# Building a graph's dense adjacency: one-hot counts copied straight to their place instead of added, and edge rows scattered to DRAM from an earlier point

## The chip, the cores and the metric

One core of one Trainium2 chip runs the whole program. The metric is device time in microseconds (us) of one execution; the kernel's times are 2628.9, 2630.4 and 2630.48 us, median 2630.4.

Engines are named as in the profile: PE is TensorE (PEld its weight loads), DVE is VectorE, ACT is ScalarE, POOL is GpSimd, SP is the engine whose queue issues most DMAs.

## What is computed

A graph has 3125 nodes of 64 features and 53,125 directed edges (50,000 drawn ones and one loop per node), sorted by destination. Four graph networks follow one another on the same edges, with residuals and norms between them:

```python
h = relu(layernorm(x))
x = x + sage(sage(h))        # agg = segment_sum(h[src], dst) / deg; h @ W_self + agg @ W_neigh + b, twice
h = relu(layernorm(x))
x = x + relu(agg(h) @ W_l + h @ W_r + b)
h = relu(layernorm(x))
x = x + cheb(h)              # three depths; segment_sum(w * h[src], dst), w from degrees, loops excluded
h = relu(layernorm(x))
for l in range(5):           # L3
    h2 = leaky(h @ W1[l] + b1[l]) @ W2[l] + b2[l]
    e = leaky(edge_attr @ We1[l] + be1[l]) @ We2[l] + be2[l]
    h = layernorm(h + segment_sum(h2[src] * e * dot_scale[l], dst) * res_w[l]) * ln_g[l] + ln_b[l]
x = x + h
```

## The kernel before

All sizes are in nodes of 128-row blocks: NB = 25 blocks, and 416 tiles (TILES) of 128 edges each. The program has these stages.

1. **Keys.** DVE derives, per edge, low and high digits of source and destination, a `key` (source block times SPAN = 12, plus destination minus the tile's first node) and a target row `slot_at` in a DRAM table `slots`; it tests whether each tile's destinations fit a window of 12 nodes, and writes the answer as `spread_i` (the flag, L1419). Every engine reads the flag and branches. The inputs here take the narrow branch, `program(1)`.
2. **Counting** (the adjacency). `adj` is a bf16 matrix in SBUF, 128 x 25 x 3136: for source low digit, source block and destination, the number of edges. For each tile a one-hot of the source's low digit (`hot_low`, 128 x 128) is multiplied by a one-hot of the key (`hot_key`, 128 x 300, `KEYS`); the product holds the counts of 25 source blocks by 12 destinations. POOL builds 7 of 8 `hot_low` (L669), DVE the eighth (L1531) and every `hot_key` (L1533), PE multiplies (L1000) into one of four PSUM banks, ACT copies the product to `counts` in SBUF (L924), and DVE adds it to `adj` at the tile's first node (L1554). Windows of neighbouring tiles overlap, so each add waits for the add before. The work runs in 26 rounds of 16 tiles (`rounds`: the first written out, the others in a hardware loop); DVE loads the 16 first nodes of a round into registers with `values_load_multi_w_load_instructions`. Semaphores: `low_ready`, `key_ready` (one-hots there), `counted` (product), `counts_ready` (copy), `added`.
3. **Dense stages.** Six products with `adj` (`dense_stage`, L1017), interleaved with projections and norms on DVE. In the third, DVE has the out-degrees and raises `diagonal_ready`; POOL takes the loops out of `adj` (L682), and PE waits for that (`loops_off`) before the fourth. When the sixth has used `adj`, DVE raises `adj_free`; SP then loads the last network's weights into `adj`'s memory (L546), and DVE waits for them (`late`) ahead of its first memset on them (L1460).
4. **Slotting**, alongside. SP fills the DRAM table with empty rows (8 DMAs of 1394 KB, L535, from a tile `empty` that POOL clears in `cat`), and loads edge rows in 26 chunks of 16 tiles (L540, L542) into two buffers, each after the scatters of the chunk two before. POOL scatters every tile's 128 rows with an indirect DMA (L686, 416 of them). In POOL's program all `hot_low` come ahead of the first scatter, and removing the loops comes ahead of chunk `DIAGONAL_AT` = 11. In SP's program all chunk loads come ahead of the wait for `adj_free` and the weights.
5. **Five layers over slots** (`bucket_edges`, L1211 to L1274 on PE), with gathers and scatters as one-hot products.

`adj`'s memory is also used by stage 1, so its 25 blocks are zeroed in two parts: 14 early by ACT, and after `slots_ready` 5 by DVE (L1527) and 6 by ACT (L905), the last of them after `lows_out` (the DMA L531).

Of the kernel before, what the change touches and what calls it, by code (L numbers as in the profile page):

```python
# [7 lines left out]
P = 128  # L8
# [19 lines left out]
OUTS = 8  # L28
# [19 lines left out]
DIAGONAL_AT = 11  # L48
FILLS = 8
SHARE = 8  # L50
# [3 lines left out]
def gnn_program(nc, x, src_t, dst_t, dst_r, attr_t, attr_rows, w_self1, w_neigh1, b_1, w_self2, w_neigh2, b_2,  # L54
# [6 lines left out]
    with ctx:  # L61
# [3 lines left out]
        def sem(name):  # L65
            return ctx.enter_context(nc.semaphore(name))
# [24 lines left out]
        def carve(shape, dt=f32):  # L91
# [168 lines left out]
        edge_keys = parts[:, :, :].rearrange("p b d -> p (b d)")[:, 0:6 * TILES].bitcast(f32)\  # L260
            .rearrange("p (k t) -> p k t", k=3)
        key = edge_keys[:, 0, :]
        src_low = edge_keys[:, 1, :]
        first_i = edge_keys[:, 2, :].bitcast(i32)

# [57 lines left out]
        low_in = sem("low_in")  # L323
        lows_seen = sem("lows_seen")
# [3 lines left out]
        counts_ready = sem("counts_ready")  # L328
# [143 lines left out]
        def _(sp):  # L472
# [13 lines left out]

            def program(wide):
# [42 lines left out]
            def narrow():  # L530
                sp.dma_start(lows_kept_in, lows[:, :, :]).then_inc(lows_out, 16)  # L531
                sp.wait_ge(filled, 2)
                by_slot = slots.rearrange("(s t) w -> s t w", t=SLOTTED)
                for k in range(FILLS):
                    sp.dma_start(by_slot[:, k * (SLOTTED // FILLS):(k + 1) * (SLOTTED // FILLS), :], empty)\  # L535
                      .then_inc(slots_empty, 16)
# [60 lines left out]
        def _(pool):  # L597
# [51 lines left out]
            nc.gpsimd.tensor_copy(ident_b[:, :], ident[:, :]).then_inc(rank_consts, 1)  # L649
            nc.gpsimd.memset(empty, 0.0).then_inc(filled, 1)  # L650
# [3 lines left out]
            def program(wide):  # L654
                if wide == 1:
                    ring = SLOTS * QUAD

                    def lows(i):
                        wait(pool, low_ready, i * (ring - ring // SHARE))
                        nc.gpsimd.tensor_copy(low_slot[:, :], src_low[:, bass.ds(i * ring, ring)]).then_inc(low_in, 1)  # L660
                        pool.wait_ge(low_in, i + 1)
                        for j in range(ring):
                            if j % SHARE == SHARE - 1:
                                continue
                            if j % OUTS == 0:

                                wait(pool, counted, i * ring + (j - ring + OUTS))
                                pool.sem_inc(lows_seen, 1)
# [660 lines left out]
        def _(v):  # L1329
# [108 lines left out]
            def program(wide):  # L1438
# [82 lines left out]
                def count_edges():  # L1521
# [14 lines left out]
                    for j in range(ahead):  # L1536
                        hot_keys(0, j)
# [518 lines left out]
```

## Time and profile before

| what | us |
|---|---|
| median of three executions | 2630.4 |
| the profiled execution | 2629.29 |
| its span (first to last instruction) | 2627.4 |
| counting, first `hot_key` to last add | 69.8 to 351.0 |
| dense stages and norms up to DVE's wait for the late weights | 351 to 872 |
| that wait on DVE | 34.0 |
| last scatter ends | 926.3 |
| five layers, first product of them to the end | from 938 |

Times in the rows count from the span's start. A duration is one instruction's from its start until its result is out; where two of an engine overlap, starts lie closer together than a duration. "xN" joins N instructions of a kind into one row; their length is then from the first's start to the last's end. "[0.27 <-ACT X L924]" means that the engine was idle for 0.27 us and that the named instruction released it; "issue" means that no wait in the profile explains the idle time. `X` in the rows stands for X1's memory too, `turned_rows` holds `hot_low`, `parts` the keys, and most tiles of stage 1 and of the last layers lie in `adj`.

### The profile page before, as it was taken

The numbers are of one execution on the slowest core, as the hardware profiler recorded it, in microseconds if no ns is written. First come the engines' busy times: TensorE is split into PE (matmuls) and PEld (weight loads), VectorE is DVE, ScalarE is ACT, GpSimd is POOL, SyncE is SP. The second block draws the span as 40 slices with busy tenths as digits, with TensorE's granted clock in tenths as the row PEclk, the third lists the DMA queues.
The fourth block names the chain that finished last, engine by engine and source line by source line (L and its number), as shares of the span: only waits on it lengthen the run. The fifth ranks groups of instructions, "written<-read, shape, count | busy, mean of one in ns | idle before, by whom it ended". The sixth has DMA issues, their size and how long they took to land.

```text
span 2627.4 us, 62621 instructions
## 1 busy us (share of the span) xinstructions
PE 2059.5 (78%) x23082; PEld 1622.1 (62%) x23082; DVE 1893.9 (72%) x3331; ACT 1105.2 (42%) x1935; POOL 1648.2 (63%) x1792
## 2 busy tenths in 40 slices
PE   2566668796778167877786899969997899969995
PEld 0111147795778145656565688848886688848884
DVE  8888887764433378888887677767776677767776
ACT  4566631111110133333333566646664566646663
POOL 2788887767777735555554377727775477727774
PEclk9999998897889589999998899989998899979997
DMA  3300002111111222323232143413443244414441
GB/s 113 111 0 0 0 15 31 27 24 20 26 26 26 44 80 85 96 85 96 85 96 101 58 132 128 131 60 122 134 134 101 70 134 134 130 48 129 132 134 55
DMA packets 229815, 207.04 MB, mean 79 GB/s; under 512 B 135891, under 2 KB 144339, under 8 KB 228539
## 3 DMA queue, kind: packets, MB, share of 16 engines
q1 hardware_dynamic: 216251, 196.33, 24.9%
q0 software_dynamic: 13312, 7.27, 1.3%
q8 instruction: 168, 2.75, 0.4%
q14 instruction: 84, 0.69, 0.1%
HBM read 151.39 MB, written 52.13 MB: 77 GB/s over the span
## 4 chain that ended last, share of the span: by engine, by line
PE 52%; DVE 21%; issue 10%; POOL 10%; ACT 4%; DVEq 2%; SPq 1%; DMA 0%; ACTq 0%; POOLq 0%
PE e_ps L1219 14%; PE agg_ps L1235 10%; PE agg_ps L1254 10%; POOL slots L686 8%; PE z_ps L1211 8%; PE agg_ps L1017 5%; DVE adj L1852 2%; DVE adj L1842 2%; DVE X L1533 2%; DVE adj L1824 2%; DVE adj L1831 2%; PE z_ps L1274 1%; PE e_ps L1126 1%; PE agg_ps L1000 1%; ACT X L924 1%
## 5 line engine op out<-in xcount | busy, mean ns | idle before, releaser
L715 POOL TENSOR_TENSOR adj<-adj 128x512 f32<-128x512 f32 x410 | 449.7, 1097 | 392.7 <-ACT adj L870 378.2
L720 POOL TENSOR_TENSOR adj<-adj 128x512 bf16<-128x512 f32 x410 | 446.6, 1089 | 303.5 <-ACT adj L876 303.5
L686 POOL DMA_INDIRECT slots<-staged,slot_at x416 | 425.9, 1024 | 130.9 <-issue 130.9
L1219 PE MATMUL e_ps<-adj 128*128 128x128 f32 x3280 | 468.9, 287 | 23.9 <-DVE adj L1831 23.9
L1815 DVE TENSOR_TENSOR adj<-e_ps,adj 128x512 f32<-128x512 f32 x410 | 283.4, 691 | 246.9 <-PE e_ps L1219 244.6
L870 ACT ACTIVATE adj<-adj 128x512 bf16<-128x512 f32 x410 | 258.3, 630 | 470.9 <-DVE adj L1824 470.9
L1219 PEld LDWEIGHTS e_ps<-adj 128*128 128x128 f32 x3280 | 410.0, 197 | 68.6 <-DVE adj L1831 68.6
L1254 PEld LDWEIGHTS agg_ps<-adj 128*128 128x128 fp8e4 x3280 | 276.4, 101 | 201.5 <-issue 187.1
L1831 DVE SCALAR_TENSOR_TENSOR adj<-adj 128x512 f32<-128x512 f32 x410 | 369.1, 900 | 36.8 <-ACT adj L863 36.7
L1017 PE MATMUL agg_ps<-parts,adj 128*128 128x194 bf16 (+1 forms) x3750 | 336.3, 252 | 66.5 <-ACT parts L953 66.5
L1254 PE MATMUL agg_ps<-adj 128*128 128x192 bf16 x3280 | 362.5, 254 | 26.8 <-POOL adj L720 26.8
L1235 PE MATMUL agg_ps<-adj 128*128 128x64 bf16 x9840 | 377.3, 193 | 0.0
L1017 PEld LDWEIGHTS agg_ps<-parts,adj 128*128 128x128 bf16 (+1 forms) x3750 | 329.0, 100 | 69.7 <-ACT parts L953 67.6
L1235 PEld LDWEIGHTS agg_ps<-adj 128*128 128x128 fp8e4 x9840 | 362.8, 98 | 3.8
L876 ACT ACTIVATE adj<-adj 128x512 bf16<-128x512 f32 x410 | 258.3, 630 | 253.2 <-POOL adj L715 248.0
L1211 PE MATMUL z_ps<-adj 64*128 64x512 f32 (+1 forms) x820 | 295.8, 674 | 8.3 <-DVE adj L1952 7.6
L863 ACT ACTIVATE adj<-z_ps,adj 128x512 f32<-128x512 f32 x410 | 275.2, 672 | 34.1 <-PE z_ps L1211 34.1
L1824 DVE TENSOR_TENSOR adj<-agg_ps,adj 128x512 f32<-128x512 f32 x410 | 278.9, 680 | 3.1 <-PE agg_ps L1235 2.9
L1000 PE MATMUL agg_ps<-X,turned_rows 128*128 128x300 bf16 x416 | 175.0, 429 | 124.7 <-DVE X L1533 104.2
L669 POOL TENSOR_SCALAR turned_rows<-iota_low,low_slot 128x128 bf16<-128x128 f16 x364 | 233.2, 657 | 46.2 <-PE agg_ps L1000 44.9
L924 ACT ACTIVATE X<-agg_ps 128x300 bf16<-128x300 f32 x416 | 172.2, 420 | 109.4 <-PE agg_ps L1000 96.5
L1000 PEld LDWEIGHTS agg_ps<-X,turned_rows 128*128 128x128 bf16 x416 | 43.5, 105 | 256.0 <-DVE X L1533 192.2
(227 smaller groups left out, 1933.6 us busy)
## 6 DMA issues: line engine op xcount, KB each, us to landing
adj<-turned_attr SPq DMA_DIRECT2D x164, 256.0 KB, 3.0
adj<-hot_sources SPq DMA_DIRECT2D x164, 256.0 KB, 3.5
adj<-hot_targets_in SPq DMA_DIRECT2D x164, 256.0 KB, 2.7
slots<-cat SPq DMA_DIRECT2D x8, 1394.0 KB, 15.0
adj<-slots SPq DMA_DIRECT2D x41, 272.0 KB, 3.2
turned_attr<-adj SPq DMA_DIRECT2D x41, 256.0 KB, 3.4
hot_sources<-adj SPq DMA_DIRECT2D x41, 256.0 KB, 2.0
hot_targets_in<-adj SPq DMA_DIRECT2D x41, 256.0 KB, 2.0
```

The source lines that it names most:

```text
L686: nc.gpsimd.indirect_dma_start(out=slots, out_offset=bass.IndirectOffsetOnAxis(ap=slot_at[:, t:t + 1], axis=0), in_=staged[:, k % 2, j, :] ...
L715: nc.gpsimd.tensor_tensor(rest_u[:, u % 2, :, :], msg_u[:, u % 2, :, :], parts_u[:, u % 3, :, 0, :], ALU.subtract).then_inc(rest_done, 1)
L720: nc.gpsimd.tensor_tensor(parts_u[:, u % 3, :, 2, :], rest_u[:, u % 2, :, :], parts_u[:, u % 3, :, 1, :], ALU.subtract).then_inc(low_done, 1)
L863: nc.scalar.activation(y_u[:, n % 2, :], z_ps[:, z_bank(n), :], ACT.Identity, bias=BE1[:, l:l + 1]).then_inc(y_done, 1)
L1017: last = nc.tensor.matmul(agg_ps[0:m, at:at + PW], adj[:, c, lo:lo + m], parts[:, c, :], start=c == 0, stop=c == NB - 1)
L1211: nc.tensor.matmul(z_ps[:, z_bank(n), :], W1Z[rows_of, l, u % 2, :, :], attr_u[rows_of, q % RING, :], start=True, stop=True).then_inc(z_do ...
L1219: last = nc.tensor.matmul(e_ps[:, n % 2, j * P:(j + 1) * P], act_u[:, n % 2, j * P:(j + 1) * P], WE2[:, l, :, :], start=True, stop=True)
L1235: last = nc.tensor.matmul(g_ps[:, n % 2, k, :], hot_src[:, q % RING * 2 + u % 2, k, :], Hp[:, b, r, :], start=r == 0, stop=r == 2)
L1254: last = nc.tensor.matmul(sums_ps[:, at % 2, :], hot_dst[:, q % RING * 2 + u % 2, k, :], parts_u[:, n % 3, k, :, :], start=first, stop=ends)
L1815: V.tensor_tensor(e_u[:, n % 2, :, :], e_ps[:, n % 2, :].rearrange("p (k d) -> p k d", d=D), bc(BE2[:, l, :], 1, UNIT), ALU.add).then_inc( ...
L1824: V.tensor_tensor(msg_u[:, n % 2, :, :], g_ps[:, n % 2, :, :], e_u[:, n % 2, :, :], ALU.mult)\
L1831: V.scalar_tensor_tensor(act_u[:, n % 2, :], y_u[:, n % 2, :], 0.1, y_u[:, n % 2, :], ALU.mult, ALU.max).then_inc(act_done, 1)
```

## The change

- `adj` is no longer added to. ACT copies each product from PSUM directly to its place in `adj`, in order, and waits for its own copy before; DVE's adds and `counts` go. ACT now loads the 16 first nodes of a round.
- A copy overwrites what the tile before wrote from the new tile's first node on. That is zero, save where both tiles share that node. So PE makes a second product per tile: the `hot_low` of the tile before by the key columns of the shared node (25 columns, one per source block), accumulated on column 0 of each block. Where nothing is shared the columns are taken from a zero area, `no_carry`. DVE works the places out in eight instructions behind the flag (`carry_i`), PE loads 16 of them per round into registers.
- DVE builds `hot_low` for eight tiles in one `tensor_tensor` of 128 x 1024, POOL builds none. `hot_key` has eight places in place of four.
- POOL goes from the flag straight to the scatters; `DIAGONAL_AT` is 16.
- SP issues the eight fills of `slots` behind the first weights, ahead of the branch.

```diff
-DIAGONAL_AT = 11
+DIAGONAL_AT = 16
-SHARE = 8
+BATCH = 8
+NO_CARRY = BATCH * KEYS
...
-        hot_key = both[:, 0:4 * KEYS].rearrange("p (s k) -> p s k", s=4)
-        counts = both[:, 4 * KEYS:8 * KEYS].rearrange("p (s k) -> p s k", s=4)
+        hot_key = both[:, 0:BATCH * KEYS].rearrange("p (s k) -> p s k", s=BATCH)
+        no_carry = both[:, NO_CARRY:NO_CARRY + KEYS]
...
@@ SP, behind the first weights (in narrow() before, behind lows_kept_in)
+            sp.wait_ge(filled, 2)
+            for k in range(FILLS):
+                sp.dma_start(by_slot[:, k * (SLOTTED // FILLS):(k + 1) * (SLOTTED // FILLS), :], empty)\
+                  .then_inc(slots_empty, 16)
@@ POOL
+            nc.gpsimd.iota(slot_of.rearrange("p (r s) -> p r s", s=BATCH), [[0, TILES // BATCH], [KEYS, BATCH]], ...)
...
-                    rounds(pool, lows, True)
@@ ACT
                 def copy_counts(i):
-                    for j in range(SLOTS):
-                        act.wait_ge(counted, i * SLOTS + (j + 1))
-                        wait(act, added, i * SLOTS + (j - SLOTS + 1))
-                        nc.scalar.activation(counts[:, j, :], agg_ps[:, j * BANK:j * BANK + KEYS], ACT.Copy)\
-                          .then_inc(counts_ready, 1)
+                    ring = SLOTS * QUAD
+                    _, first = nc.values_load_multi_w_load_instructions(first_i[...], engines=[act.engine], ...)
+                    for j in range(ring):
+                        at = j % SLOTS * BANK
+                        act.wait_ge(counted, i * ring + (j + 1))
+                        wait(act, added, i * ring + j)
+                        nc.scalar.activation(adj[:, :, bass.ds(first[j], SPAN)],
+                                             agg_ps[:, at:at + KEYS].rearrange("p (c n) -> p c n", n=SPAN), ACT.Copy)\
+                          .then_inc(added, 1)
+                act.wait_ge(adj_zero, NB)
+                rounds(act, copy_counts, True)
@@ PE, count_edges
+                    _, carry = nc.values_load_multi_w_load_instructions(carry_i[...], engines=[pe.engine], ...)
                     for j in range(ring):
-                        if j % SHARE == SHARE - 1:
-                            pe.wait_ge(key_ready, i * ring + (j + 1))
-                        else:
-                            pe.wait_ge(low_ready, i * (ring - ring // SHARE) + (j - j // SHARE + 1))
+                        if j % BATCH == 0:
+                            pe.wait_ge(low_ready, i * (ring // BATCH) + (j // BATCH + 1))
                         pe.wait_ge(key_ready, i * ring + (j + 1))
-                        wait(pe, counts_ready, i * ring + (j - SLOTS + 1))
-                        nc.tensor.matmul(..., hot_low[:, j, :], hot_key[:, j % 4, :], start=True, stop=True)
+                        wait(pe, added, i * ring + (j - SLOTS + 1))
+                        last = nc.tensor.matmul(to, hot_low[:, j, :], hot_key[:, j % BATCH, :], start=True, stop=True)
+                        if not starts:
+                            of = both[:, bass.ds(carry[j], KEYS)].rearrange("p (c n) -> p c n", n=SPAN)[:, :, 0]
+                            last = nc.tensor.matmul(to.rearrange("p (c n) -> p c n", n=SPAN)[:, :, 0],
+                                                    hot_low[:, (j - 1) % ring, :], of,
+                                                    start=False, stop=True, skip_group_check=True)
+                        last.then_inc(counted, 1)
@@ DVE, behind the flag
+            link(V.tensor_tensor(cmp[:, :], last_node[:, :], first_node[:, :], ALU.subtract))
+            link(V.tensor_tensor(cmp[:, :], cmp[:, :], slot_of[:, :], ALU.add))
+            link(V.tensor_scalar(cmp[:, :], cmp[:, :], float(NO_CARRY), None, ALU.subtract))
+            link(V.tensor_tensor(window_f[:, 1:TILES], last_node[:, 0:TILES - 1], first_node[:, 1:TILES], ALU.is_equal))
+            link(V.tensor_tensor(cmp[:, 0:TILES - 1], cmp[:, 0:TILES - 1], window_f[:, 1:TILES], ALU.mult))
+            link(V.tensor_scalar(carry_i[:, 1:TILES], cmp[:, 0:TILES - 1], float(NO_CARRY), None, ALU.add))
+            link(V.memset(carry_i[:, 0:1], NO_CARRY))
+            link(V.memset(no_carry, 0.0))
+            v.sem_inc(carry_ready, 1)
@@ DVE, count_edges (hot_keys and tiles with the adds go)
+                    def hot(i):
+                        for j in range(ring):
+                            if j % BATCH == 0:
+                                wait(v, counted, i * ring + (j - BATCH + 1))
+                                V.tensor_tensor(hot_low[:, j:j + BATCH, :], bc(iota_low[:, :], 1, BATCH),
+                                                bc(src_low[:, bass.ds(i * ring + j, BATCH)], 2, P), ALU.is_equal)\
+                                 .then_inc(low_ready, 1)
+                            wait(v, counted, i * ring + (j - BATCH + 2))
+                            V.tensor_scalar(hot_key[:, j % BATCH, :], iota_key[:, :], key[:, bass.ds(i * ring + j, 1)],
+                                            None, ALU.is_equal).then_inc(key_ready, 1)
+                    rounds(v, hot, True)
```

## Rows read from the trace of the kernel before

**Rows 1.** The page's first line.

```profile
span 2627.4 us, 62621 instructions
```

**Rows 2.** Busy time by stretch: engines in the page's order, TensorE clock, DMA share, GB/s.

```profile
69.80:351.00 281.20, 175.03 (x416) 43.50 (x416) 234.67 (x885) 173.22 (x417) 235.49 (x380) 1.00 0.07 20
...
872.00:906.00 34.00, 0.00 (x0) 0.00 (x0) 0.08 (x1) 0.00 (x0) 25.77 (x28) 0.50 0.41 66
```

**Rows 3.** Groups of 69.8 to 351: busy us, mean ns, idle before and its releasers.

```profile
L669 POOL TENSOR_SCALAR turned_rows<-iota_low,low_slot 128x128 bf16<-128x128 f16 x350 | 223.7, 655 | 46.0 <-PE agg_ps L1000 44.9
L1000 PE MATMUL agg_ps<-X,turned_rows 128*128 128x300 bf16 x416 | 175.0, 429 | 124.7 <-DVE X L1533 104.2 <-ACT X L924 6.7 <-POOL turned_rows L669 4.0
L924 ACT ACTIVATE X<-agg_ps 128x300 bf16<-128x300 f32 x416 | 172.2, 420 | 109.4 <-PE agg_ps L1000 96.5 <-DVE adj L1554 2.6
L1554 DVE TENSOR_TENSOR adj<-adj,X 128x300 bf16 x416 | 156.8, 377 | 12.2 <-ACT X L924 6.0
L1533 DVE TENSOR_SCALAR X<-iota_key,parts 128x300 bf16<-128x300 f16 x416 | 128.0, 308 | 34.3 <-issue 29.8 <-PE agg_ps L1000 4.5
L1000 PEld LDWEIGHTS agg_ps<-X,turned_rows 128*128 128x128 bf16 x416 | 43.5, 105 | 256.0 <-DVE X L1533 192.2 <-ACT X L924 34.5 <-issue 27.0
```

**Rows 4.** Waits of 69.8 to 351: total us, times, longest.

```profile
DVE X L1533 <- issue: 29.8, 22, 3.4
...
DVE adj L1554 <- ACT X L924: 6.0, 30, 0.5
```

**Rows 5.** Timeline of counting: start, length, instruction, idle before.

```profile
69.84 0.59 DVE L1533 TENSOR_SCALAR X<-iota_key,parts 128x300 bf16<-128x300 f16 x3
...
70.16 0.91 PE L1000 MATMUL agg_ps<-X,turned_rows 128*128 128x300 bf16 x3 [20.40 <-DVE X L1533]
...
202.45 0.30 DVE L1533 TENSOR_SCALAR X<-iota_key,parts 128x300 bf16<-128x300 f16 x1 [1.25 <-issue]
...
350.12 0.86 DVE L1554 TENSOR_TENSOR adj<-adj,X 128x300 bf16 x2 [0.27 <-ACT X L924]
```

**Rows 6.** A 128 x 1024 one-hot of the first layer: ns least/median/most.

```profile
L1842 DVE TENSOR_TENSOR adj<-iota_lo,adj x82: 1207/1213/1812, 949.1 to 1428.2; 128x1024 fp8e4<-128x1024 f32 x82
```

**Rows 7.** Timeline around the flag.

```profile
37.23 0.59 DVE L1406 TENSOR_TENSOR adj<-adj 128x415 f32<-128x415 f32 x1
...
59.89 8.50 ACT L905 ACTIVATE adj<-zero 128x1568 f32<-128x1568 f32 x6 [37.72 <-DVEq L1434]
```

**Rows 8.** Scatters under other work (timeline), and their group of 603 to 926.

```profile
346.74 0.98 POOL L686 DMA_INDIRECT slots<-staged,slot_at  x1 [0.30 <-issue]
...
354.34 1.64 POOL L686 DMA_INDIRECT slots<-staged,slot_at  x1 [0.30 <-issue]
...
597.27 5.65 DVE L1658 TENSOR_TENSOR cat<-cat,rdeg 128x64 f32<-128x64 f32 x1
...
L686 POOL DMA_INDIRECT slots<-staged,slot_at x240 | 247.3, 1030 | 75.9 <-issue 75.9
```

**Rows 9.** Timeline of SP's queue.

```profile
18.77 0.43 SPq L485 DMA_DIRECT2D bet<-beta  x1
52.73 0.34 SPq L531 DMA_DIRECT2D lows_kept_in<-adj  x1
53.12 8.66 SPq L535 DMA_DIRECT2D slots<-cat  x8
...
82.54 1.88 SPq L540 DMA_DIRECT2D staged<-attr_rows  x1
```

**Rows 10.** Timeline around the loops' removal and the late weights.

```profile
596.86 6.23 POOL L682 TENSOR_TENSOR adj<-adj,X 128x3072 bf16<-128x3072 bf16 x2 [19.42 <-DVEq L1623]
...
846.30 0.42 DVE L1667 TENSOR_TENSOR cat<-e_ps,Bp 128x256 f32<-128x256 f32 x1 [0.19 <-DVE stat L1682]
...
887.89 2.07 SPq L546 DMA_DIRECT2D adj<-w  x2
...
906.03 0.59 DVE L1460 MEMSET adj<- 64x640 f32 x1 [33.95 <-DMA adj<-we]
```

More of the change, by code:

```diff
@@ L27 @@
 PW = 3 * D + 2
-OUTS = 8
 HALF = (NB + 1) // 2
@@ L655, in program @@
                 if wide == 1:
[L656 to L662, printed above, removed]
-                            if j % SHARE == SHARE - 1:
[L664 to L668, printed above, removed]
-                            nc.gpsimd.tensor_scalar(hot_low[:, j, :], iota_low[:, :],
-                                                    low_slot[:, j:j + 1], None, ALU.is_equal)\
-                              .then_inc(low_ready, 1)
-                    rounds(pool, lows, True)
                     pool.wait_ge(slots_ready, 1)
@@ L919, in copy_counts @@
                 def copy_counts(i):
-                    for j in range(SLOTS):
-                        act.wait_ge(counted, i * SLOTS + (j + 1))
-                        wait(act, added, i * SLOTS + (j - SLOTS + 1))
-                        nc.scalar.activation(counts[:, j, :], agg_ps[:, j * BANK:j * BANK + KEYS], ACT.Copy)\
-                          .then_inc(counts_ready, 1)
-                rounds(act, copy_counts, True, TILES // SLOTS)
+                    ring = SLOTS * QUAD
+                    _, first = nc.values_load_multi_w_load_instructions(
+                        first_i[0:1, bass.ds(i * ring, ring)], engines=[act.engine], min_val=0, max_val=NODES - 1,
+                        bass_reorder=False,
+                        skip_runtime_bounds_check_because="the narrow program's tiles begin at real nodes")
+                    for j in range(ring):
[7 more added lines that the diff above has]
+                rounds(act, copy_counts, True)
                 taken_roots = [0]
@@ L1536, in count_edges @@
-                    for j in range(ahead):
-                        hot_keys(0, j)
-                    v.wait_ge(adj_zero, NB)
-                    def tiles(i, last=False):
-                        _, first = nc.values_load_multi_w_load_instructions(
-                            first_i[0:1, bass.ds(i * ring, ring)], engines=[v.engine], min_val=0, max_val=NODES - 1,
-                            bass_reorder=False,
-                            skip_runtime_bounds_check_because="the narrow program's tiles begin at real nodes")
-                        for j in range(ring):
-                            if not last or j + ahead < ring:
-                                wait(v, counted, i * ring + (j + ahead - 3))
-                                hot_keys(i, j + ahead)
-                            if j % 2 == 0:
-                                v.wait_ge(counts_ready, i * ring + (j + 2))
-                            wait(v, added, i * ring + j)
-                            to = adj[:, :, bass.ds(first[j], SPAN)]
-                            V.tensor_tensor(to, to, counts[:, j % SLOTS, :].rearrange("p (c n) -> p c n", n=SPAN),
-                                            ALU.add).then_inc(added, 1)
@@ L1557, in count_edges @@
-                    rounds(v, tiles, True, ROUNDS - 1)
-                    tiles(ROUNDS - 1, last=True)
+                    def hot(i):
+                        for j in range(ring):
+                            if j % BATCH == 0:
[6 more added lines that the diff above has]
+                                            None, ALU.is_equal).then_inc(key_ready, 1)
```

39 lines of the change are left out of this document (17 added, 22 removed).

## The prediction

> **What bounds the kernel now.** The page's first line comes first: the span is 2627.4 us [rows 1], the profiled execution 2629.3, so 1.9 us lie around the span, and the median of the runs is 1.1 us above that execution. The change touches two places, so I read the trace by stretch, not the shares of the whole span.
>
> The first place is counting, 69.8 to 351.0, 281.2 us for 416 tiles, 0.676 us a tile or 10.8 us a round of 16 [rows 2]. Which engine sets it? The groups of this stretch [rows 3] show POOL 223.7 us busy and waiting for PE in between, ACT 172.2, PE 175.0, each waiting mostly for another. DVE is 234.7 us busy, overlaps counted once [rows 2], and of its idle time most (29.8 us) is "issue": once per round it sits about 1.3 us while it loads 16 first nodes into registers [rows 4, 5]. 234.7 + 29.8 leave 17 us of true waiting. DVE is the bound: a key, an add, and an eighth of a `hot_low` for every tile, plus the round's registers.
>
> The second place is behind the dense stages: DVE reaches its first late-weight memset at 872.1 and starts it at 906.0, released by the weights' DMA [rows 10]; nothing but POOL's scatters runs in those 34.0 us [rows 2]. The weights are late since SP issues them from 887.9 on [rows 10], and SP is late since its chunk loads, which stand ahead, wait for scatters that themselves began only when POOL had built its last `hot_low`. DVE raised `adj_free` already at about 846.3 [rows 10]. The last 240 scatters (1.03 us busy plus 0.32 idle, 1.35 each [rows 8]) run from 603 to 926, behind that wait too; but PE comes to the layers' first product only at 936, once DVE has set the weights up, so scatters that end sooner win nothing more there. So the tail is worth 34.0 us and not more.
>
> **The parts of the change.**
>
> *Late weights.* `adj_free` 846.3, plus the present distance from SP's first weight DMA to DVE's start, 906.0 - 887.9 = 18.1 us, gives 864.4, all shifted by what counting gains; DVE wants them at 872.1 by the same shift. 7.7 us to spare: the wait of 34.0 goes, and nothing takes its place, provided SP has left its chunk loop.
>
> *Is SP out in time?* POOL can start its scatters when `slot_at`, the fills and the first chunk are there. The fills are issued from about 19.2 (SP's queue is empty then [rows 9]) and took 53.1 to 82.5, 29.4 us, for issue and transfer together [rows 9]: over at about 48.6, before `lows_kept_in` goes out at 52.7, so neither that nor ACT's last zeroed blocks are delayed. `slots_ready` moves from 59.9 to 63.4 (below). 256 scatters precede the loops' removal; at 1.35 us they end at 409, far ahead of the 596.9 [rows 10] less the gain. They would be late only above 1.90 us each. Behind the removal (603.1 less the gain) come 160 scatters, 215 us: over at 818 less the gain, the chunk loads some 40 us earlier. SP is waiting at `adj_free` when it comes. In the dense stages the scatters only move; the DVE product under POOL's removal (5.65 us for 64 columns [rows 8]) stays as it is.
>
> *Eight instructions behind the flag.* Two-input ones of 416 columns take 0.59 plus 0.03 [rows 7]; four of the eight are such, two have one input, two are small: 3.5 us (5.0 at most). They delay `slots_ready`, DVE's five zeroed blocks and ACT's six (8.5 us from 59.9 [rows 7], now from 63.4, over at 71.9), and so the start of counting, 69.8 to 73.3. Then ACT loads its first registers; the longest such gap on DVE was 3.4 [rows 4]. First copy at 76.7, by when keys and products are there. 6.9 us later than the first key now.
>
> *ACT becomes the pacer.* A copy takes 0.420 us [rows 3], and the next may not start before it is out. Nothing in the trace shows ACT waiting for itself. The nearest row is the end of counting: two DVE adds, each waiting for the one before on `added`, with a register in the address, take 0.86 together [rows 5] where one alone takes 0.42: 0.44 from start to start. The far end is an engine's wait for another with such an address, 0.20 us (6.0 over 30 [rows 4]): 0.62. I take 0.47, near the row that is the same wait on another engine. 416 x 0.47 = 195.5. The destination, 25 pieces of 12 elements, is what DVE's add wrote at its usual rate, so I add nothing for it.
>
> The Trainium skill (ScalarE: Activation LUTs, What ACT_TABLE_LOAD costs) gives an ACTIVATE with immediates 186 ns plus 0.833 ns a column, which is 436 ns for 300 columns, and lets neighbours overlap by some 93 ns. The trace has 420 ns; by the page the copies would sum to 6.7 us more. The overlap is what the copy's wait for itself takes away.
>
> *Registers.* 25 further rounds: DVE stood idle 1.25 us [rows 5] per round, ACT gets the same: 31.3 us. PE loads 16 as well, but it may be four tiles (1.9 us) ahead of ACT and meets its own 1.3 us while ACT has four products left and its own load to come: hidden. Uncovered it would cost up to another 31.
>
> *PE.* Three products in a row started 0.24 us apart [rows 5]: (0.91 - 0.43) / 2, keys being there. A second weight load (0.105 [rows 3]) and 25 columns more are bounded by another 0.24: 0.48 a tile at most if they follow as closely. PE needs less than that if loads hide behind products. I price it at nothing, the copies hiding it; that cover is thin.
>
> *DVE.* A key every 0.15 us (three in 0.59 [rows 5]) to 0.31 [rows 3], 16 of them and two batches of 1024 columns at 1.21 (the nearest row, another output type [rows 6]): 4.8 to 7.4 us a round, against ACT's 16 x 0.47 + 1.25 = 8.8. A batch waits for the tile eight back, and holds up no key that PE needs for another seven tiles, 3.3 us, against some 1.5 us of work. Hidden.
>
> *POOL's 364 `hot_low`* vanish at no gain of their own; they hid behind DVE.
>
> **The sum.** Counting ends at 76.7 + 195.5 + 31.3 = 303.5 in place of 351.0: 47.5. With 34.0 that is 81.5; 2629.3 - 81.5 = 2547.8 for an execution like the profiled one, 1.1 more against the median: **2549**.
>
> **Rivals.**
>
> *Counting keeps most of its time.* Either the copy's wait for itself costs 0.62: 258 + 31, end at 366, a loss of 15 against the 34 won: 2611. Or PE's two products don't overlap: 0.43 + 0.10 + a little over 0.1 is about 0.65, which gives 2624. For it: neither is in the trace. Against: the DVE pair, and the 0.24. A middle of 0.53 a tile gives 2574.
>
> *DVE or POOL hold each other up.* POOL's scatters now run under all of counting. A scatter beside keys took 0.98, one beside a DVE product of two SBUF operands 1.64 [rows 8]. If each batch of `hot_low` in turn stood behind a scatter of 0.98, a round would be 2 x 2.19 + 16 x 0.28 = 8.9 us, just over ACT's 8.8: some 3 us lost. If keys stood behind scatters too, perhaps 1 us a round: 2575. If every scatter before the removal took 1.64 plus 0.30, it would be 1.94 against the 1.90 allowed, 10 us late at the fourth dense stage: 2559. The Trainium skill (SBUF — State Buffer, Who interferes with whom) says that DVE in a two-port mode and GpSimd lock one another out for a whole instruction, while a product of two SBUF inputs contends only with GpSimd's reads. The one scatter beside keys shows no such lock, and the one beside the product was the longer.
>
> *The other side: ACT's copy is slower than DVE's add was.* The change breaks even where a copy costs (351.0 + 34.0 - 76.7 - 31.3) / 416 = 0.666 us. Above that it loses 4.2 us per 0.01. At 0.70, from 24-byte pieces at odd starts written by ACT plus the 0.20 wait, counting ends at 399 and the time is 2644. Against it: DVE wrote the same pieces without a penalty; ACT's price for them isn't in the trace.
>
> *It does not do what it says:* the late weights stay the release, as SP or the scatters are held elsewhere. Only counting's 47.5 would be won: 2583. 7.7 us of slack and a POOL that is idle for 140 us before the removal speak against.
>
> **Chances.** My forecast, 2530 to 2574: 0.60. (2530 is 0.44 a copy and 1.0 us a round: 100 us.) Counting keeps its time, 2575 to 2625: 0.22. Locks: 0.06. Weights still late: 0.04. Slower: 0.08, which is the slower case by over 0.2% (5 us, about what a measurement of this kernel can tell from none); 0.01 of the second case lies within it. Faster: 0.91. The range, which leaves 2 in 10 out, is 2530 to 2600.
>
> **What would show it.** No L1554, and ACT's copies on `adj` 0.45 to 0.50 us apart with a gap of 1.25 each 16: else the ACT term is wrong, and what releases ACT (PE, or nothing) says which rival holds. DVE's registers gap gone. Counting over near 303. The scatters from about 64, with a pause before L682's successor. DVE's first late-weight memset released by DVE itself, weights issued right behind `adj_free`. Everything from the first dense product to there, and the layers, unchanged but for the shift. The prediction is wrong if the copies are over 0.55 us apart or PE's products are.

## Result and the profile after

The changed kernel takes 2601.6 us (median of four runs, 2599.9 to 2601.7), the kernel before 2630.4 (2628.9 to 2631.0): ratio 0.989, 95% interval 0.987 to 0.991. It is 28.9 us faster, where 81.4 were forecast; the time lies 1.6 us above the range. The profiled execution took 2601.7, its span is 2599.9.

The page after, its first line and the chain that ended last:

```profile
span 2599.9 us, 62392 instructions
...
PE 59%; DVE 20%; ACT 10%; issue 7%; ACTq 2%; POOL 2%; DVEq 0%; DMA 0%; SPq 0%; POOLq 0%
PE e_ps L1220 14%; PE agg_ps L1017 12%; PE agg_ps L1236 10%; PE agg_ps L1255 10%; PE z_ps L1212 8%; ACT adj L914 7%; DVE adj L1844 2%; DVE adj L1834 2%; DVE adj L1816 2%; DVE adj L1823 2%; PE e_ps L1127 1%; PE z_ps L1275 1%; DVE outs L1627 1%; ACT adj L868 1%; POOL adj L699 1%
```

The copies (`ACT adj L914`) are in the chain with 7% of the span, and "ACTq", ScalarE's sequencer, appears with 2%: time in which the copy wasn't running and the chain still went through ScalarE.

Counting first, which answers to [rows 2, 3]: the stretch from the first copy to the last one's end (columns as in [rows 2]), and the groups of it.

```profile
76.00:355.10 279.10, 177.39 (x830) 86.42 (x828) 172.02 (x463) 184.46 (x416) 218.91 (x193) 1.00 0.18 24
```

```profile
L914 ACT ACTIVATE adj<-agg_ps 128x300 f32 x416 | 184.5, 444 | 97.5 <-PE agg_ps L998 66.5 <-ACT adj L914 28.1 <-PE agg_ps L995 2.8
L995 PE MATMUL agg_ps<-X,turned_rows 128*128 128x300 bf16 x415 | 164.0, 413 | 99.7 <-ACT adj L914 67.9 <-DVE X L1547 3.1
L1547 DVE TENSOR_SCALAR X<-iota_key,parts 128x300 bf16<-128x300 f16 x412 | 116.2, 312 | 94.7 <-PE agg_ps L998 92.7
L998 PE MATMUL agg_ps<-X,turned_rows 128*128 x415 | 102.9, 248 | 0.0
L1543 DVE TENSOR_TENSOR turned_rows<-iota_low,parts 128x1024 bf16<-128x1024 f16 x51 | 62.3, 1222 | 6.4 <-PE agg_ps L998 5.9
```

Counting ends at 355.1, 4.1 us later than before. ScalarE is 184.5 us busy and 97.5 idle in it. Its timeline across the end of a round, start, length, idle before:

```profile
202.22 0.42 ACT L914 ACTIVATE adj<-agg_ps 128x300 f32 x1 [0.17 <-PE agg_ps L998]
202.81 0.50 ACT L914 ACTIVATE adj<-agg_ps 128x300 f32 x1 [0.17 <-ACT adj L914]
203.48 0.51 ACT L914 ACTIVATE adj<-agg_ps 128x300 f32 x1 [0.17 <-ACT adj L914]
205.08 0.42 ACT L914 ACTIVATE adj<-agg_ps 128x300 f32 x1 [1.09 <-PE agg_ps L998]
```

Inside a round the copies stand 0.59 to 0.68 apart: 0.42 or 0.50 long, with 0.17 idle between them in all but one of 390 gaps (that one is 0.48), whichever instruction the profile names as the releaser. So constant a gap is the sign that the releaser named here doesn't matter. The 97.5 of idle time above are 2.8 ahead of the first copy, 390 gaps that come to 66.0 (0.169 in the mean), and 25 pauses between rounds of 1.15 (28.7). The whole stretch is then 184.5 + 66.0 + 28.7 = 279.2, against 279.1 measured. (The 66.5 in the row is something else: the part of the idle time that ended with PE, pauses among it.)

The second place answers to [rows 8 to 10]. Timeline of POOL's removal of the loops, then of the late weights:

```profile
602.64 6.24 POOL L666 TENSOR_TENSOR adj<-adj,X 128x3072 bf16<-128x3072 bf16 x2 [168.32 <-DVEq L1615]
```

```profile
852.50 1.32 SPq L547 DMA_DIRECT2D adj<-w  x2
...
877.64 0.76 DVE L1916 TENSOR_TENSOR adj<-cat,stat 128x576 f32<-128x576 f32 x1
878.48 0.59 DVE L1470 MEMSET adj<- 64x640 f32 x1
```

POOL waited 168 us for the removal, its 256 scatters long done; SP was free when `adj_free` rose and issued the weights at 852.5; the memset that waited 34.0 us before now starts behind DVE's own instruction. From the end of counting to that memset's place it is 523.3 us (521.1 before). No run isolates these 2.2 us. In the traces of the runs below the same distance lies between 520.6 and 523.6, and with the scatters held back (hold_scatters) it is 523.4, so the early scatters aren't their cause. So: 34.0 won, 4.1 and 2.2 lost, 27.7 in all, and the span is 27.5 shorter.

### The profile page after: what moved, and what is told of

It is laid out like the page before. It is cut to its first block, busy times and chain, and to the rows that moved or that the text cites. A ratio compares the mean times of both kernels' runs of the same rounds, so it can differ in the third digit from the quotient of the medians.

```text
span 2599.9 us, 62392 instructions
## 1 busy us (share of the span) xinstructions
PE 2065.3 (79%) x23497; PEld 1666.0 (64%) x23498; DVE 1835.4 (71%) x2922; ACT 1117.4 (43%) x1936; POOL 1434.9 (55%) x1403
## 4 chain that ended last, share of the span: by engine, by line
PE 59%; DVE 20%; ACT 10%; issue 7%; ACTq 2%; POOL 2%; DVEq 0%; DMA 0%; SPq 0%; POOLq 0%
PE e_ps L1220 14%; PE agg_ps L1017 12%; PE agg_ps L1236 10%; PE agg_ps L1255 10%; PE z_ps L1212 8%; ACT adj L914 7%; DVE adj L1844 2%; DVE adj L1834 2%; DVE adj L1816 2%; DVE adj L1823 2%; PE e_ps L1127 1%; PE z_ps L1275 1%; DVE outs L1627 1%; ACT adj L868 1%; POOL adj L699 1%
## 5 line engine op out<-in xcount | busy, mean ns | idle before, releaser
L704 POOL TENSOR_TENSOR adj<-adj 128x512 bf16<-128x512 f32 x410 | 446.4, 1089 | 303.5 <-ACT adj L860 303.5
L670 POOL DMA_INDIRECT slots<-staged,slot_at x416 | 452.3, 1087 | 184.7 <-issue 130.5
L995 PE MATMUL agg_ps<-X,turned_rows 128*128 128x300 bf16 x416 | 164.2, 413 | 124.1 <-ACT adj L914 67.9
L914 ACT ACTIVATE adj<-agg_ps 128x300 f32 x416 | 184.5, 444 | 97.5 <-PE agg_ps L998 66.5
L1547 DVE TENSOR_SCALAR X<-iota_key,parts 128x300 bf16<-128x300 f16 x416 | 117.1, 312 | 94.7 <-PE agg_ps L998 92.7
```

The source lines that it names most:

```text
L670: nc.gpsimd.indirect_dma_start(out=slots, out_offset=bass.IndirectOffsetOnAxis(ap=slot_at[:, t:t + 1], axis=0), in_=staged[:, k % 2, j, :] ...
L704: nc.gpsimd.tensor_tensor(parts_u[:, u % 3, :, 2, :], rest_u[:, u % 2, :, :], parts_u[:, u % 3, :, 1, :], ALU.subtract).then_inc(low_done, 1)
L914: nc.scalar.activation(adj[:, :, bass.ds(first[j], SPAN)], agg_ps[:, at:at + KEYS].rearrange("p (c n) -> p c n", n=SPAN), ACT.Copy)\
```

## Experiments

Times are medians, beside 2601.6 for the changed kernel; "counting" is from the first copy's start near 76 to the last one's end. The kernel before, measured again beside each group of runs, stood at 2631.4 to 2632.5.

```profile
L451 ACTq EVENT_SEMAPHORE  x415: 17/17/17, 76.4 to 354.6; - x139
```

```profile
L914 ACTq FUSED_REGOPS  x416: 37/37/37, 75.9 to 354.6; - x139
L914 ACT ACTIVATE adj<-agg_ps x416: 420/423/508, 76.0 to 354.7; 128x300 f32 x139
```

In the trace each instruction carries one wait: EVENT_SEMAPHORE the one for `added` (the copy before), FUSED_REGOPS the one for `counted` (the product), the copy none. From the end of a copy it is 0.03 us to the start of the first, 0.055 from there to the second, and 0.083 from there to the next copy: 0.168.

The Trainium skill (Perfetto Trace Analysis, Identifying Dependency Chains) tells the reader to look at an instruction's own text for the semaphores on which it waits; here that shows that the instructions which wait are not the copy.

### 1. static_self: the destination without a register

```diff
-nc.scalar.activation(adj[:, :, bass.ds(first[j], SPAN)],
+nc.scalar.activation(adj[:, :, j * SPAN:(j + 1) * SPAN],
```

> ACT's copies go to sixteen fixed places in the adjacency (tile j of a round to columns 12j to 12j+11) in place of the tile's own; the wait for the copy before and the register loads stay. The adjacency is not built, so later values are meaningless. Theory A, the wait of ACT for its own copy sets counting's pace: the gap between copies stays 0.17 us; only the copies at odd starts get shorter (0.51 to 0.42), counting 279 to about 269 us, total about 2592. Rival B, the register in the address causes the gap: gaps fall to 0.05 or less and counting to about 220 us. Rival C, PE's two products set the pace: counting stays at 279.

Measured: 2552.2 (ratio to before 0.969, 0.967 to 0.972), counting ends at 304.1. Timeline of two rounds:

```profile
75.95 8.11 ACT L914 ACTIVATE adj<-agg_ps 128x300 bf16<-128x300 f32 x16 [2.80 <-PE agg_ps L995]
84.51 8.11 ACT L914 ACTIVATE adj<-agg_ps 128x300 bf16<-128x300 f32 x16 [0.45 <-PE agg_ps L998]
```

Sixteen copies in 8.11 us are (8.11 - 0.42) / 15 = 0.51 apart, all 0.42 long: the gap is 0.09. FUSED_REGOPS is gone; EVENT_SEMAPHORE still waits for `added`, and the copy itself now waits for `counted`. So half of the gap belongs to the register in the address, not to the wait. Neither theory had that: A expected 0.17, B 0.05 or less. Of the 51.0 us that counting is shorter, the gaps are 30.3 (390 x 0.078), the copies 9.3 (all are at even starts now, see 9), and the pauses between rounds, 0.69 in place of 1.15, are 11.4.

### 2. static_free: the wait for itself loosened too

```diff
-wait(act, added, i * ring + j)
+wait(act, added, i * ring + j - 8)
```

on top of static_self.

> As static_self, but a copy waits for the copy eight before, which is always out: ACT no longer waits for itself. The adjacency is not built. Theory A: copies overlap, less than 0.45 us from start to start, counting falls by 55 us or more against static_self, until PE or DVE bounds it (190 to 215 us). Rival C, PE sets the pace: counting stays within 10 us of static_self. Rival D, DVE held by POOL's scatters sets it: the same, with PE released by DVE's keys.

Measured: 2512.1 (0.954, 0.951 to 0.957), counting ends at 263.4.

```profile
75.95 5.35 ACT L914 ACTIVATE adj<-agg_ps 128x300 bf16<-128x300 f32 x16 [2.81 <-PE agg_ps L995]
82.51 5.69 ACT L914 ACTIVATE adj<-agg_ps 128x300 bf16<-128x300 f32 x16 [1.20 <-PE agg_ps L998]
```

In the first round copies are (5.35 - 0.42) / 15 = 0.33 apart, each begun 0.09 us before the one ahead is out (0.08 in the mean of all rounds). The Trainium skill (ScalarE: Activation LUTs, What ACT_TABLE_LOAD costs) says that neighbouring ACTIVATEs overlap by some 93 ns; this trace agrees. The wait for itself costs 0.17 to 0.18 a copy here (0.51 against 0.33 or 0.34), and within a round PE keeps up with 0.33: it has room that the changed kernel doesn't use. Counting is 40.7 us shorter than in static_self and not 55, since the pauses between rounds grew from 0.69 to 1.75. The same with the register kept wasn't tried: windows of neighbouring tiles overlap, and such a kernel races.

### 3. no_second: one product per tile

```diff
-                        if not starts:
+                        if False:
```

The product of the shared nodes is left out, so counts of shared nodes are lost.

> The second product of each tile is left out (shared nodes lose the earlier tile's counts); the rest is as in the changed kernel, PE's register loads too. Theory A: PE is hidden behind the copies, counting changes by under 5 us, total within 5 us of 2601. Rival C, PE sets the pace: counting falls by 30 us or more, total 2570 or less.

Measured: 2602.2 (0.988, 0.986 to 0.991), counting ends at 355.3, copies 444 ns long with gaps of 0.17, as in the changed kernel.

```profile
L914 ACT ACTIVATE adj<-agg_ps 128x300 f32 x416 | 184.8, 444 | 97.4 <-ACT adj L914 62.9 <-PE agg_ps L995 34.3 <-issue 0.2
```

PE is not the pacer; the second product is free, as priced.

### 4. pair_wait: one wait for two products

```diff
-act.wait_ge(counted, i * ring + (j + 1))
+if j % 2 == 0:
+    act.wait_ge(counted, i * ring + (j + 2))
```

> ACT waits for PE's products only at even tiles, for two at once, so that an odd tile's copy has one wait, for the copy before. Same results. Theory A1, the 0.17 us is the time from a copy's end to its semaphore being seen: nothing changes, or counting gets some us longer since two products must be there. Rival A2, the second wait instruction is what costs: at odd tiles the gap falls by 0.05 to 0.1 us, counting by 10 to 20 us, total 2581 to 2591.

Measured: 2592.0 (0.985, 0.982 to 0.987), counting ends at 344.1.

```profile
201.03 0.96 ACT L915 ACTIVATE adj<-agg_ps 128x300 f32 x2 [0.17 <-PE agg_ps L999]
202.16 1.03 ACT L915 ACTIVATE adj<-agg_ps 128x300 f32 x2 [0.17 <-PE agg_ps L999]
```

In a pair the second copy waits only for the first: 0.96 - 2 x 0.42 = 0.12 between them by the rounded row, 0.114 in the mean of all pairs, 0.168 where there are two waits. With one wait FUSED_REGOPS carries it, and there is no EVENT_SEMAPHORE (207 during counting in place of 415). So a second wait costs 0.054, that of an instruction of its own. Rival A2 holds, with the time 1 us above its range.

### 5. unrolled, and unrolled_wait_on_copy

ScalarE's rounds are written out (unrolled, the control), so that the number waited for is a constant; then the wait for itself is hung on the copy, behind the address instruction, which keeps `counted`; no EVENT_SEMAPHORE is left.

```diff
-                rounds(act, copy_counts, True)
+                for i in range(ROUNDS):
+                    copy_counts(i)
...
-                        wait(act, added, i * ring + j)
-                        nc.scalar.activation(adj[:, :, bass.ds(first[j], SPAN)], ...).then_inc(added, 1)
+                        copy = nc.scalar.activation(adj[:, :, bass.ds(first[j], SPAN)], ...)
+                        if i * ring + j > 0:
+                            copy._wait_ge(added, i * ring + j)
+                        copy.then_inc(added, 1)
```

> ScalarE's 26 rounds of the counting are written out in place of the hardware loop; the waits stand where they stood. It is the control of the next run. In the compiled order an instruction that sets up the register address stands in front of every copy and carries the copy's waits, and one register computation per tile works out the number waited for; writing the rounds out takes away that computation and the loop's branch. If these sit in the gap of 0.17 us between copies, it falls to 0.12 or below and counting ends 20 us earlier (2580). If they run ahead of the wait, the gap stays 0.17, only the pause per round falls by 0.1 to 0.3 us, and the time is 2595 to 2603.

> As unrolled, and the wait of the copy for the copy before it (added) hangs on the copy itself; the instruction that sets up the register address stays in front and waits for the product alone. Theory A (the gap of 0.17 us is 0.09 of the wait and 0.08 of the address instruction, which runs only when the wait is over): the address is now set up while the copy before runs, the gap falls to 0.09 to 0.10, 390 x 0.08 = 31 us less than unrolled, 2565 to 2575. Theory B (a copy with a register in its address takes 0.17 us to start wherever its wait hangs): gap 0.17 and the time of unrolled. Theory C (two waits cost more than one): half of A, some 15 us.

Measured: 2593.2 (0.986, 0.984 to 0.988) and 2543.6 (0.967, 0.965 to 0.969). First unrolled, then the other:

```profile
200.14 0.50 ACT L914 ACTIVATE adj<-agg_ps 128x300 f32 x1 [0.17 <-ACT adj L914]
201.35 0.42 ACT L914 ACTIVATE adj<-agg_ps 128x300 f32 x1 [0.71 <-PE agg_ps L999]
201.95 0.42 ACT L914 ACTIVATE adj<-agg_ps 128x300 f32 x1 [0.17 <-PE agg_ps L999]
```

```profile
202.86 7.40 ACT L913 ACTIVATE adj<-agg_ps 128x300 f32 x16 [1.02 <-PE agg_ps L1001]
```

Writing the loop out leaves the gap at 0.17 and shortens the pause per round from 1.15 to 0.79, a little more than the 0.3 expected at most: counting ends at 347.4. Moving one wait behind the address instruction takes the gap to 0.03: this round has (7.40 - 0.42) / 15 = 0.465 from start to start, and over the whole stretch 390 gaps are 0.032 in the mean and a copy 0.445. Counting ends at 296.1, 51.3 earlier than in unrolled: the gaps fell from 67.0 to 12.3 (54.7), and 25 pauses are longer, 0.91 in place of 0.79 (3.1). The theory that the address instruction explains it stands, though it gave only 31: it had left out EVENT_SEMAPHORE, which is gone too.

Gaps by what lies between the end of one copy and the start of the next, then: 0.032 (nothing: the copy itself waits for `added`), 0.091 (EVENT_SEMAPHORE, in static_self), 0.114 (the address instruction, in pair_wait), 0.168 (both). EVENT_SEMAPHORE adds 0.054 to 0.059, the address instruction behind the wait 0.077 to 0.082, and the two simply add.

### 6. lazy_act: registers one by one

```diff
-_, first = nc.values_load_multi_w_load_instructions(first_i[0:1, bass.ds(i * ring, ring)], ...)
 for j in range(ring):
+    _, node = nc.values_load_multi_w_load_instructions(first_i[0:1, bass.ds(i * ring + j, 1)], ...)
```

> ScalarE loads one first node right before each tile's waits in place of sixteen ahead of each round. If a register load of one value fits under the copy that runs (0.42 us), the pause of 1.15 us per 16 copies goes: 25 x 1.0 = 25 us less, the gap of 0.17 stays, 2575 to 2580, and then TensorE's own pause for its 16 places (about 1.3 to 1.8 us, against four products ahead of ScalarE, 2.4 us) stays hidden. If the load reads memory only after the copy before has ended or takes over 0.4 us itself, each tile gets longer: 0.1 us a tile would be 42 us more, 2615 to 2640.

Measured: 2589.4 (0.984, 0.983 to 0.986), counting ends at 343.3. The 25 pauses fell from 1.15 to 0.38 in the mean (19.1 us), but the 390 gaps grew from 0.169 to 0.187 (6.9 us), so the time lies above the 2575 to 2580 expected. The register loads themselves, in the changed kernel (16 values) and here (one value):

```profile
L906 ACTq TENSOR_LOAD <-parts x26: 1008/1023/1131, 74.1 to 344.0; - x26
```

```profile
L908 ACTq TENSOR_LOAD <-parts x416: 271/278/445, 74.0 to 342.3; - x139
```

The pause of the changed kernel was mostly ScalarE's own register load, as priced, and PE's was hidden behind it.

### 7. hold_scatters: the tail undone

```diff
-DIAGONAL_AT = 16
+DIAGONAL_AT = 11
...
                     pool.wait_ge(slots_empty, 16 * FILLS)
+                    pool.wait_ge(added, TILES)
```

> The changed kernel with GpSimd's scatters held until the last copy of the counting, and the loops' removal ahead of chunk 11 as before; nothing else. If the early scatters are what took away VectorE's wait for the late weights, it comes back: the scatters begin near 355 in place of 65, the weights' DMA goes out near 892, the wait is 34 to 38 us long and the time is 2634 to 2640. If they also slowed VectorE's one-hots under them, counting would end earlier than 355.1 by what that cost. If the wait is short of 20 us, something else of the change had removed it.

Measured: 2635.2 (1.001, 1.000 to 1.002). SP issued the first late weight at 893.65, and DVE waited:

```profile
355.69 1.16 POOL L671 DMA_INDIRECT slots<-staged,slot_at  x1 [344.95 <-ACT adj L915]
...
893.65 2.30 SPq L547 DMA_DIRECT2D adj<-w  x2
...
912.15 0.59 DVE L1471 MEMSET adj<- 64x640 f32 x1 [33.99 <-DMA adj<-we]
```

The whole 33.6 us come back with that wait. Counting ended at 354.7, 0.4 earlier: 193 scatters beside it cost ScalarE's stretch next to nothing. They did stretch some of DVE's keys, which ScalarE's pace hid. The keys in the changed kernel, then with the scatters held:

```profile
L1547 DVE TENSOR_SCALAR X<-iota_key,parts x412: 251/299/538, 75.9 to 348.8; 128x300 bf16<-128x300 f16 x138
```

```profile
L1548 DVE TENSOR_SCALAR X<-iota_key,parts x411: 284/298/301, 75.9 to 348.4; 128x300 bf16<-128x300 f16 x137
```

The longest key took 0.54, where a scatter takes 0.95 and more: no key stood for a whole scatter.

### 8. unrolled_lazy, unrolled_lazy_both, unrolled_lazy_pe8

On unrolled_wait_on_copy: ScalarE's loads one by one; PE's too; PE's eight at a time instead.

```diff
 for j in range(ring):
+    if j % BATCH == 0:
+        _, carry = nc.values_load_multi_w_load_instructions(carry_i[0:1, bass.ds(i * ring + j, BATCH)], ...)
```

> As unrolled_wait_on_copy (2543.6), and ScalarE loads one first node per tile in place of sixteen per round. If the load, the address and the next copy's start all fit under the copy that runs (0.42 us), copies follow one another at 0.46 to 0.47 with no pause: 25 x 0.93 = 23 us less, counting over near 273, 2518 to 2525. If the load of one value takes longer than a copy, or TensorE (its second product, its own pause per round, and a granted clock of 0.60 in this stretch of the kernel before it) becomes the pacer, the copies show a gap behind TensorE and the time stays within 2530 to 2545.

> As unrolled_lazy, and TensorE too loads its place one per tile. If TensorE's pause per round had become visible, this takes it away and the time is 5 to 15 us below unrolled_lazy. If it was hidden by the four products ahead, no change. If one load per tile holds up TensorE's queue, 0.1 us a tile and more: 10 to 40 us above.

> As unrolled_lazy (2543.9), and TensorE loads its places eight at a time in place of sixteen. In unrolled_lazy each of the 25 pauses of 0.9 to 1.1 us of ScalarE ends with TensorE's first product behind its sixteen register loads, which are longer than what four finished products cover at this pace (4 x 0.465 = 1.9 us). If the length of the loads is what shows, eight take about half, the cover of 1.9 us is enough for each, ScalarE's pauses fall to under 0.3 us, counting ends near 280 and the time is 2520 to 2530. If a load has a large fixed part (with one load per tile TensorE's products stood 0.80 us apart), two per round show as much as one: 2540 to 2548.

Measured: 2543.9 (0.967, 0.965 to 0.968), 2671.1 (1.015, 1.013 to 1.016) and 2530.0 (0.962, 0.960 to 0.963). ScalarE in the first, PE in the second, ScalarE in the third:

```profile
203.87 2.24 ACT L913 ACTIVATE adj<-agg_ps 128x300 f32 x5 [1.11 <-PE agg_ps L1001]
```

```profile
200.88 0.41 PE L998 MATMUL agg_ps<-X,turned_rows 128*128 128x300 bf16 x1 [0.46 <-issue]
201.69 0.41 PE L998 MATMUL agg_ps<-X,turned_rows 128*128 128x300 bf16 x1 [0.35 <-issue]
```

```profile
196.26 7.49 ACT L913 ACTIVATE adj<-agg_ps 128x300 f32 x16 [0.47 <-PE agg_ps L1002]
```

PE's register loads in the changed kernel (16 values, and as long in unrolled_lazy), in unrolled_lazy_pe8 (eight) and in unrolled_lazy_both (one):

```profile
L985 PEldq TENSOR_LOAD <-parts x26: 1102/1107/1307, 56.8 to 342.5; - x26
```

```profile
L990 PEldq TENSOR_LOAD <-parts x52: 588/592/755, 56.8 to 279.5; - x52
```

```profile
L989 PEldq TENSOR_LOAD <-parts x415: 294/299/479, 75.5 to 423.5; - x139
```

With copies some 0.47 apart PE's sixteen values are no longer covered by the products ahead, and their pause, 0.89 us in the mean, takes the place of ScalarE's (0.91 in unrolled_wait_on_copy): loading ScalarE's registers one by one wins nothing. One load per tile on PE leaves it idle for 0.35 to 0.46 each time ("issue") and makes PE the pacer at 0.80 a tile, 127 us above unrolled_lazy, where at most 40 was expected. Eight at a time leave pauses of 0.38 per round in the mean, counting ends at 285.2, and the kernel is the fastest of those that leave nothing out: 101.6 us below the kernel before beside it, 71.6 below the changed one. Both ends of the expectation for this run were too sharp: two short loads are neither free nor as long as one of sixteen. By the three rows a load has a fixed part: one value takes 0.30, eight take 0.59, under twice that. Two loads of eight are together no shorter than one of sixteen (1.18 against 1.11); what helps is that each has products of its own ahead of it.

### 9. static_odd: odd starts

```diff
-nc.scalar.activation(adj[:, :, j * SPAN:(j + 1) * SPAN],
+nc.scalar.activation(adj[:, :, j * SPAN + 1:(j + 1) * SPAN + 1],
```

> The changed kernel with the copies' destination fixed at compile time, at an odd column (12 j + 1), against static_self, whose columns are even (12 j; 2552). The adjacency is not built. In the changed kernel's trace copies to an even first node take 0.42 us each and of those to an odd one 53% take 0.49 to 0.51. If the odd start alone sets it, copies take 0.42 or 0.50 us by a pattern in j, the mean is 0.46 to 0.50, and the time is 17 to 33 us above static_self, 2569 to 2585. If the length hangs on the data or on GpSimd's scatters, all copies stay at 0.42 and the time is 2552.

Measured: 2564.6 (0.974, 0.973 to 0.976). One line's instructions (least, median, most ns), static_self and then static_odd:

```profile
L914 ACT ACTIVATE adj<-agg_ps x416: 421/421/423, 75.9 to 303.7; 128x300 bf16<-128x300 f32 x139
```

```profile
L914 ACT ACTIVATE adj<-agg_ps x416: 423/460/508, 75.9 to 316.8; 128x300 bf16<-128x300 f32 x139
```

An odd start makes the copies 462 ns in the mean in place of 421, and counting 13 us longer (not 17, as the pause per round fell from 0.69 to 0.54), so the time is 4 us below the range expected. The start alone lengthens them: nothing else differs between the two runs. Why half of the odd ones take 0.42 and half 0.51 stays open.

## Why the prediction was wrong

By its own steps:

**The failed step is ScalarE's pace**, "I take 0.47", and it is two terms. Measured: 0.444 + 0.17. Counting was to end at 303.5 and ended at 355.1, which is 51.6 of the 52.6 us by which the time was missed: 416 copies and their gaps took 184.5 + 66.0 = 250.5 in place of 195.5 (+55.0), the pauses 28.7 in place of 31.3, the start 76.0 in place of 76.7. By the profiled executions the miss is 53.9, and the rest of it are the 2.2 us of the dense stages. The prediction named the sign itself: it is wrong if the copies are over 0.55 apart, and they are 0.59 to 0.68.

*The wait for itself*, 45.2 of it (66.0 against 416 x 0.05). The prediction took it from the pair of DVE adds [rows 5]: "0.86 together where one alone takes 0.42: 0.44". That subtraction assumes that both are 0.42 long. The instructions of that line in this window, in the trace of the kernel before, say otherwise:

```profile
L1554 DVE TENSOR_TENSOR adj<-adj,X x2: 315/366/418, 350.1 to 350.7; 128x300 bf16 x2
L1554 DVEq FUSED_REGOPS  x1: 46/46/46, 350.6 to 350.6; - x1
```

The second is 0.315 long, so it began at 350.98 - 0.315 = 350.665, 0.545 after the first and 0.13 after its end, with the address instruction of 46 ns in between. ScalarE's copies with the same single wait stand 0.54 apart (pair_wait). The row had the right price; it was read wrongly. With 0.55 a copy the sum is 76.7 + 228.8 + 31.3 = 336.8, and the time about 2582, within the range. What the pair couldn't show is the second wait (0.05 a copy), which stands ahead of the address instruction as an instruction of its own. The far end of the bounds, 0.62 from another engine's wait [rows 4], was the nearer one: 0.42 + 0.17 is 0.59. That it was near is partly luck: its 0.20 is DVE's wait for a copy of ScalarE, and the 0.17 measured are the three parts of experiment 5.

*The destination*, 9.8 of it (184.5 against 416 x 0.42). "25 pieces of 12 elements ... I add nothing": about half of the copies to odd first nodes take 0.50. The rival named the 24-byte pieces at odd starts as the price that isn't in the trace; it is real, 0.024 in the mean, and far from the 0.666 a copy at which the change breaks even.

**Right:** *Late weights.* 34.0 forecast, 34.0 gone; undone, 33.6 came back. SP's first weight DMA went out 18.5 us ahead of DVE's start in hold_scatters (18.1 forecast), so the slack after is 878.4 - 852.5 - 18.5 = 7.4 (7.7 forecast). *Eight instructions*: 53.01 to 56.7, 3.7 us (3.5). The first copy comes at 75.98 (76.7 forecast), but by two errors that cancel: DVE passed the flag 1.3 us later than before, so ACT's zeroed blocks began at 64.66 and not 63.4, and from their end to the first copy it was 2.8 us and not 4.8. *Registers*: 1.15 per round (1.25), ScalarE's own (lazy_act). *PE and DVE hidden*: no_second moves nothing; a batch takes 1.22 (1.21), and DVE waits 92.7 us of the stretch for PE. *Scatters*: from 64.9, and no lock that the time shows.

**Right only at the pace that came:** PE's loads, "hidden" by four tiles ahead. At the forecast pace they would have shown, as in unrolled_lazy (0.89 per round), though at no cost, since that pause stands where ScalarE's had stood. The scatters took 1.14 and 0.31 idle beside the counting, 1.45 and not 1.35, so the 256 ahead of the loops' removal ended at 434 and not 409; POOL's 168 us of waiting behind them hid it.

**The rivals.** The case that came is the first rival, with 0.22: counting keeps its time, by its first half, a wait for itself of 0.62, which gave 2611. It was 9.4 too high: 11 us of counting, since mean pace and pause were 0.60 and 1.15, and 2.2 the other way in the dense stages. Its second half, products that don't overlap, is refuted by no_second and static_free (0.33 a tile with both products). Locks, weights still late, and slower didn't come. The range ended at 2600 because the chance of this rival was spread evenly over 2575 to 2625 and its upper half left out; the rival had one worked-out price with a row of its own, and the range should have reached to that.

## What to carry to other kernels

Take a start-to-start distance from starts and durations of the single instructions, not from a joined row less a duration seen elsewhere: 0.545 in place of the 0.47 taken, times 416, would have put 31 of the 52.6 us into the forecast. In a chain of short instructions where each waits for the one before, look at which instruction carries the wait. Whatever small instruction stands between that wait and the work (one that computes an address, one that only holds a second wait) adds its time in every link, and hanging the wait on the last instruction was worth 50 us here. Register loads are hidden only as long as what is ahead of them lasts: a faster pacer uncovers the next engine's.

## What the runs showed of the hardware

- A copy that waits for the copy before it on the same engine starts 0.03 us after it. It is 0.09 if that wait is an instruction of its own ahead of the copy, 0.11 if it is on the address instruction, 0.17 with both instructions between, though they are recorded with 17 and 37 ns.
- ScalarE writes 12-element bf16 pieces at even starts in 421 ns for 300 elements, at odd ones in 462 in the mean (423 to 508).
- A register load of one value takes 0.28 us on ScalarE and 0.30 on PE, one of sixteen 1.02 and 1.11, one of eight 0.59 on PE. One per tile leaves PE idle for about 0.4 us each; on ScalarE, where the copy that runs covers it, it adds 0.02 to the gap (lazy_act) and next to nothing in unrolled_lazy.
- TensorE's granted clock in counting was 1.00 (2.4 GHz) with the changed kernel, where PE was busy for 177 of 279 us, and 0.64 in the mean, between that level and 1.2 GHz, in static_self, busy for 169 of 228. Neither made PE the pacer. In unrolled_lazy_pe8, the fastest that leaves nothing out, it was 0.50 (1.2 GHz) all through counting. Nor do the pauses follow the clock: they are 0.91 us in unrolled_wait_on_copy at 0.60 and 0.89 in unrolled_lazy at 0.96, and the two take the same time.

```profile
76.00:304.00 228.00, 169.26 (x830) 85.77 (x828) 161.30 (x463) 175.03 (x416) 180.10 (x156) 0.64 0.17 23
```

```profile
76.00:285.20 209.20, 157.19 (x830) 86.41 (x828) 151.90 (x463) 184.63 (x417) 161.25 (x155) 0.50 0.18 25
```
